# Attention block on eight cores: token mean and token copies placed behind the first tile's scores and exponentials, and the first tile's scores scaled in two halves

## The chip, the cores and the metric

The kernel runs on all 8 cores of one Trainium2 chip. Each core runs the same program on its own order of the images and writes one image of the output. The cores exchange nothing. The metric is the device time in microseconds of the slowest core.

## The reference, cut to what matters

Two blocks follow each other on x of shape (8, 256, 32, 32). The first is an attention with 64 inner channels over the 1024 positions of each image, its scores divided by a distance between positions, then a 256 x 256 map, a batch norm over all images, a residual and a relu. The second is a group norm, a full attention with 256 channels, a projection and a residual.

```python
q, k, v = Wq @ x, Wk @ x, Wv @ x               # q, k: 64 rows
relation = softmax((q.T @ k) / dist, axis=-1)  # 1024 x 1024 per image
u = Wu @ (relation @ v.T).T
x = relu(batch_norm(u) + x)                    # mean and variance over all 8 images
h = group_norm(x)
attn = softmax(q1.T @ k1 * C ** -0.5)          # second attention, own image only
out = x + proj_w @ (v1 @ attn.T) + proj_b
```

The batch norm needs the first attention of all 8 images, so each core computes it for all 8, and the second block for its own image.

## The kernel before, in words

**Tiles and steps.** The first block is cut into 64 tiles of 128 query positions, 8 tiles to an image. All engines run one loop over steps g = 0, 1, 2, ...; tables (V_SPLIT, TOK_LOAD, HI_AT, QK and others, lines 72 to 93) say at which step a piece of side work stands in each engine's own order. Every engine works strictly in its written order and waits on semaphores.

**One tile of the first block.** TensorE multiplies queries by keys into PSUM (`scores_0`, line 425: four matmuls, high and low part of the keys for each half of 512 keys). VectorE multiplies by the inverse distances, takes the row maximum (`scale_scores`, line 967: one multiply with running maximum over 128 x 1024, a read of the accumulator, a negation into neg_max). ScalarE takes the exponentials with neg_max as bias (`exponentials`, line 822). The weights must then be transposed: tiles 0 and 1 by TensorE (`turn_first`, line 487), with copies of the high part by ScalarE (`take_first_hi`, line 787) and of the low part by VectorE (`take_first_lo`, line 1006); from tile 2 on VectorE transposes 32 x 32 blocks (`turn_blocks`, line 993), four DMAs move quadrants (`move_quadrants`, line 340, on SP; for tile 2 ScalarE issues two of them, `move_late_quadrants`, line 794), ScalarE and GpSimd split into high and low part (`take_hi`, `take_lo`). `attend` (line 444) multiplies the transposed weights by the values.

**The values of image 0.** They are x itself, transposed (tokens), less a mean row. `centre` (line 527) makes this mean by a matmul of the first token chunk with a constant; VectorE copies it into shift (line 1076); GpSimd subtracts it from the tokens, two chunks at a time (`shift_tokens`, line 1264); ScalarE copies the high part (`split_v`, line 772); GpSimd makes the low part (`split_v_lo`, line 1273); `attend` of tile 0 waits for all four pairs one after the other, GpSimd issuing the four shifts before the four low parts.

**The start.** TensorE runs 16 warm-up matmuls, projects queries and keys of the first half of image 0 (`project_qk(0, 0)`), runs WARM_HALF = 8 more warm-up matmuls, projects the second half, then runs `centre`, which waits for the first token load, and then enters the loop. ScalarE copies the keys (`take_k`), the queries (`take_q`), and doubles the keys onto the lower partitions (`double_k0`, line 829), then runs `split_v(0, 0)` and `split_v(0, 1)` ahead of its loop, so ahead of the first exponentials; pairs 2 and 3 stand at steps 0 and 1. VectorE makes the low parts of the keys (`take_k_lo`) and queries, copies the mean and then scales tile 0.

**SP's queue.** SP issues in order: the query and key weights, four pieces of x of image 0, the inverse distances of tile 0 (line 317), tokens (line 318), the other constants with the identity matrix (line 320, waited for by the scaling of tile 1 and by the transposes of tile 0), tokens (line 322), the two weights wv and wu (lines 324 and 325), then x of image 1 (`load_x`, line 352, each half behind the projection that frees its buffer), the parameters (line 366), and the loop of moves and loads. wv and wu are used by `fold(0)` at step 7.

The few lines that fix the order at the start:

```python
V_SPLIT = {(0, 2): 0, (0, 3): 1}               # line 80: (image, pair): step
project_qk(0, 1)                               # line 631, TensorE
centre()
for g in range(TILES + A_LAG + 1):
...
for h in range(2):                             # line 843, ScalarE, ahead of its loop
    split_v(0, h)
```

Of the kernel before, what the change touches and what calls it, by code (L numbers as in the profile page):

```python
# [16 lines left out]
ALU = mybir.AluOpType  # L17
# [6 lines left out]
P = 128  # L24
B, C, SIDE = 8, 256, 32
# [3 lines left out]
HALF = N // 2  # L29
# [3 lines left out]
LOWEST = -3.4028235e38  # L33
SCALE1 = C ** -0.5
COUNT = B * N
TILES = B * NT
# [6 lines left out]
WARM_LAYER = 4  # L43
WARM_HALF = 8
Z_SLOTS = 10
# [22 lines left out]
def at_step(table, g):  # L68
# [10 lines left out]
           for b in range(1, B) for p in range(NT // 2)}  # L79
V_SPLIT = {(0, 2): 0, (0, 3): 1}  # L80
V_SPLIT |= {(b, p): NT * (b - 1) + (6 if b == 1 else 5) + p for b in range(1, B) for p in range(NT // 2)}
# [21 lines left out]
def attention_blocks(nc, x, x_tok, wqk_t, wu0_t, wv0, qkv_w, wp_t_in, params, consts, out):  # L103
# [3 lines left out]
    with ExitStack() as ctx:  # L107
        def sb(name, shape, dt=F32):
            return ctx.enter_context(nc.sbuf_tensor(name, shape, dt))
# [4 lines left out]
        def sem(name):  # L114
            return ctx.enter_context(nc.semaphore(name))

        def sems(name):
# [50 lines left out]
        row_max = sb("row_max", [P, NT])  # L168
        neg_max = sb("neg_max", [P, NT])
        row_sum = sb("row_sum", [P, NT])  # L170
        inv_sum = sb("inv_sum", [P, NT])
# [42 lines left out]
        pt_lo_dve = sem("pt_lo_dve")  # L214
        first_turned, first_hi, first_lo = (
            sem(s) for s in ("first_turned", "first_hi", "first_lo"))
        last_turned, last_hi, last_lo = (sem(s) for s in ("last_turned", "last_hi", "last_lo"))
# [25 lines left out]
        def half(h):  # L243
            return slice(h * HALF, (h + 1) * HALF)
# [62 lines left out]
        def _(sp):  # L307
            def load_first_x(h):
# [14 lines left out]
                .then_inc(tok_loaded[1], 16)  # L323
            sp.dma_start(wv_raw, by_rows(wv0)).then_inc(w0_loaded, 16)
            sp.dma_start(wu_t, by_rows(wu0_t)).then_inc(w0_loaded, 16)

            def double_k1(part):
# [36 lines left out]
            for h in range(2):  # L364
                load_x(1, h)
            sp.dma_start(par[:, :, :].rearrange("p n k -> p (n k)"), params).then_inc(par_loaded, 16)
            for g in range(TILES + 1):
# [31 lines left out]
        def _(pe):  # L399
# [25 lines left out]
            def scores_0(n):  # L425
# [10 lines left out]
                for i in range(4):  # L436
                    part, h = (i % 2, i // 2) if n == 0 else (i // 2, i % 2)
                    if n == 0:
                        pe.wait_ge((k0_hi_twice, k0_lo_twice)[part], h + 1)
                    last = mm(s_ps[n % 2][:, h, :], qs[:, b % 2, rows(t)],  # L440
                              kt[:, 2 * (b % 2) + part, half(h)], part == 0, part == 1)
                last.then_inc(scores[0], 1)

# [187 lines left out]
            project_qk(0, 1)  # L631
            centre()
            for g in range(TILES + A_LAG + 1):
                if g < TILES:
                    scores_0(g)
                if g == W0_FOLD:
                    fold(0)
# [122 lines left out]
        def _(act):  # L760
# [81 lines left out]
            take_q(0, 1)  # L842
            for h in range(2):
                split_v(0, h)

# [117 lines left out]
        def _(dve):  # L963
            def less_hi(o, whole, hi):
                return nc.vector.tensor_tensor(o, whole, hi.bitcast(F32), ALU.subtract)  # L965

            def scale_scores(n):

                t = n % NT
                if n == 0:  # L970
                    dve.wait_ge(dist_loaded, 16)
                if n == 1:
# [101 lines left out]
            take_k_lo(0, 1)  # L1074
            dve.wait_ge(shift_ps, 1)
            nc.vector.tensor_copy(shift[:, :], a_ps[:, 0, 0:C]).then_inc(shift_ready, 1)  # L1076
            for g in range(TILES + A_LAG + 1):
                if g < TILES:
                    scale_scores(g)
                if g == 0:  # L1080
                    take_q_lo(0, 1)
                if g in (1, 2):
# [294 lines left out]
```

## Time and profile before

| what | value |
|---|---|
| median of 3 runs | 427.67 us (411.21, 427.67, 429.62) |
| profiled execution, its own time | 411.11 us |
| its span on the slowest core (core 7) | 409.2 us |
| spans of the 8 cores | 404.3 to 409.2 us |
| TensorE matmul busy | 393.1 us (96%) |
| VectorE busy | 328.1 us (80%) |
| ScalarE busy | 285.2 us (70%) |
| GpSimd busy | 284.4 us (70%) |

The time of an execution is the slowest core's span and some 1.9 us around it. All times in rows are counted from the first instruction of that core. A busy share is a mean over the span; the first 30 us, in which the change lies, are not like the rest.

### The profile page before, as it was taken

The numbers are of one execution on the slowest core, as the hardware profiler recorded it, in microseconds if no ns is written. First come the engines' busy times: TensorE is split into PE (matmuls) and PEld (weight loads), VectorE is DVE, ScalarE is ACT, GpSimd is POOL, SyncE is SP. The second block draws the span as 40 slices with busy tenths as digits, with TensorE's granted clock in tenths as the row PEclk, the third lists the DMA queues.
The fourth block names the chain that finished last, engine by engine and source line by source line (L and its number), as shares of the span: only waits on it lengthen the run. The fifth ranks groups of instructions, "written<-read, shape, count | busy, mean of one in ns | idle before, by whom it ended". The sixth has DMA issues, their size and how long they took to land.

```text
span 409.2 us, 6681 instructions; the slowest of 8 cores (404.3 to 409.2 us)
## 1 busy us (share of the span) xinstructions
PE 393.1 (96%) x2196; PEld 331.4 (81%) x2196; DVE 328.1 (80%) x534; ACT 285.2 (70%) x518; POOL 284.4 (70%) x203
## 2 busy tenths in 40 slices
PE   8598999999999999999999999999998999999996
PEld 8367767877887888788778878988887987888996
DVE  0569899979989898898899889979976268688853
ACT  2674798699789868877996898588857325435551
POOL 0453699999999998997998999889957310012330
PEclk9989999999999999999999999999999999999999
DMA  7927849846974885697469646855774000025532
GB/s 179 302 53 191 235 105 267 217 119 145 272 202 104 223 242 129 139 256 198 102 147 278 195 107 153 222 114 125 158 204 103 2 0 2 0 59 113 129 88 78
DMA packets 48978, 60.94 MB, mean 149 GB/s; under 512 B 5424, under 2 KB 43824, under 8 KB 48560
## 3 DMA queue, kind: packets, MB, share of 16 engines
q1 hardware_dynamic: 48368, 59.99, 57.4%
q10 hardware_dynamic: 576, 0.52, 0.4%
q8 instruction: 18, 0.29, 0.3%
q14 instruction: 16, 0.13, 0.1%
HBM read 19.60 MB, written 1.05 MB: 50 GB/s over the span
## 4 chain that ended last, share of the span: by engine, by line
PE 60%; DVE 18%; DMA 7%; ACT 5%; issue 5%; SPq 2%; POOL 1%; DVEq 0%; ACTq 0%
PE a_ps L401 32%; PE m_ps L401 14%; PE s_ps L401 13%; DVE turned L1001 7%; DMA pt<-turned 4%; DVE pexp L980 4%; DMA tok<-x_tok_dram 3%; ACT pexp L825 2%; SPq L300 2%; PE s_ps L574 1%; DVE qs L965 1%; DVE neg_max L1219 1%; DVE z_diff L1028 1%; ACT pexp L907 1%; POOL tok L1269 1%
## 5 line engine op out<-in xcount | busy, mean ns | idle before, releaser
L1284 POOL TENSOR_TENSOR pt_lo<-pt,pt_hi 128x1024 fp32r<-128x1024 f32 (+2 forms) x48 | 110.0, 2292 | 53.7 <-ACT pt_hi L763 53.2
L1001 DVE STREAM_TRANSPOSE turned<-pexp 128x1024 f32<-128x1024 f32 x69 | 142.3, 2062 | 3.2 <-ACT pexp L907 3.2
L401 PE MATMUL a_ps<-v,pt_hi 128*128 128x512 f32 (+1 forms) x416 | 137.3, 377 | 2.9 <-DVE z_diff L1028 1.3
L401 PE MATMUL a_ps<-v,pt_lo 128*128 128x256 f32 x376 | 98.7, 281 | 0.0
L825 ACT ACTIVATE pexp<-pexp,neg_max 128x1024 f32<-128x1024 f32 x64 | 73.8, 1153 | 27.6 <-DVE neg_max L985 27.5
L401 PEld LDWEIGHTS a_ps<-v,pt_hi 128*128 128x128 f32 x416 | 75.7, 189 | 18.1 <-POOL pt_lo L1284 2.5
L980 DVE CUSTOM_DVE_ANT_0 pexp<-s_ps,fixed 128x1024 f32<-128x1024 f32 x64 | 77.9, 1217 | 5.1 <-PE s_ps L401 5.0
L401 PE MATMUL s_ps<-kt,qs 128*128 128x512 f32 x256 | 75.3, 417 | 1.8 <-DVE row_max L980 1.3
L401 PEld LDWEIGHTS a_ps<-v,pt_lo 128*128 128x128 f32 x376 | 71.2, 189 | 2.6
L1284 POOL TENSOR_TENSOR in_lo<-pt,in_hi 128x1024 fp32r<-128x1024 f32 x21 | 50.5, 2406 | 23.8 <-ACT in_hi L763 23.8
L763 ACT ACTIVATE pt_hi<-pt 128x1024 fp32r<-128x1024 f32 (+4 forms) x55 | 51.4, 947 | 21.5 <-DMA pt<-turned 21.2
L401 PE MATMUL a_ps<-v,in_hi 128*128 128x512 f32 (+1 forms) x176 | 61.2, 388 | 0.0
L401 PEld LDWEIGHTS s_ps<-kt,qs 128*128 128x128 f32 x256 | 48.0, 190 | 16.3 <-issue 7.0
L1269 POOL TENSOR_TENSOR tok<-tok,shift 128x512 f32<-128x512 f32 x32 | 41.6, 1303 | 16.3 <-DVE shift L1076 15.2
L1028 DVE SCALAR_TENSOR_TENSOR z_diff<-a_ps,inv_sum,z 128x256 f32<-128x256 f32 x62 | 30.0, 484 | 23.3 <-ACT gram_w L813 20.6
L1294 POOL TENSOR_TENSOR z<-z_diff,gram_w 128x256 fp32r<-128x256 f32 x62 | 46.4, 748 | 0.0
L401 PE MATMUL a_ps<-v,in_lo 128*128 128x256 f32 x168 | 43.9, 281 | 0.0
L1276 POOL TENSOR_TENSOR v<-tok,v 128x512 fp32r<-128x512 f32 x32 | 41.4, 1296 | 0.0
L401 PEld LDWEIGHTS a_ps<-v,in_hi 128*128 128x128 f32 x176 | 32.5, 188 | 6.6 <-issue 0.3
L401 PEld LDWEIGHTS m_ps<-z 128*128 128x128 f32 x256 | 34.8, 189 | 2.9 <-issue 0.8
L401 PE MATMUL m_ps<-z 128*128 128x260 f32 x256 | 36.1, 283 | 0.4 <-DVE qs L965 0.4
L763 ACT ACTIVATE in_hi<-pt 128x1024 fp32r<-128x1024 f32 x21 | 22.2, 1058 | 18.9 <-DMA pt<-turned 18.9
(141 smaller groups left out, 551.5 us busy)
## 6 DMA issues: line engine op xcount, KB each, us to landing
pt<-turned SPq DMA_DIRECT2D x272, 128.0 KB, 2.7
tok<-x_tok_dram SPq DMA_DIRECT2D x16, 512.0 KB, 6.5
x_raw<-x_dram SPq DMA_DIRECT2D x14, 512.0 KB, 5.8
kt<-kt SPq DMA_DIRECT2D x6, 512.0 KB, 4.8
x_raw<-x_dram SPq DMA_DIRECT2D x4, 256.0 KB, 6.3
tok<-qkv_w_dram SPq DMA_DIRECT2D x1, 768.0 KB, 6.3
out_dram<-u SPq DMA_DIRECT2D x3, 256.0 KB, 2.3
fixed<-consts_dram SPq DMA_DIRECT2D x1, 576.0 KB, 11.8
```

Of the source, the lines that this page charges most:

```text
L300: engine.dma_start(pt[:, slot, i, :, :].rearrange("p a c -> p (a c)"), turned_32[i * QUAD:(i + 1) * QUAD, slot, :, :, :] .rearrange("r q a ...
L401: return nc.tensor.matmul(o, a, b, start=start, stop=stop)
L574: last = nc.tensor.transpose(s_ps[0][:, i % 2, rows(part)], z[:, n % Z_SLOTS, first:first + P].bitcast(F32), ident)
L763: return nc.scalar.activation(o, i, ACT.Copy)
L825: nc.scalar.activation(pexp[:, n % 2, :], pexp[:, n % 2, :], ACT.Exp, bias=neg_max[:, t:t + 1], accum_out=row_sum[:, t:t + 1])\
L980: nc.vector.tensor_tensor_reduce(out=pexp[:, n % 2, :], in0=s_ps[n % 2][:, :, :].rearrange("p h n -> p (h n)"), in1=inv_dist[:, first:firs ...
L1001: nc.vector.transpose(turned_32[:, slot, :, :, :].rearrange("p q a c -> p a q c"), pexp[:, n % 2, :].rearrange("p (a r q) -> p a q r", a=N ...
L1028: nc.vector.scalar_tensor_tensor(z_diff[:, n % 2, :] if is_wide(0, n) else low, a_ps[:, n % 2, 0:C], inv_sum[:, t:t + 1], tile[:, Z_HI:Z_H ...
L1269: nc.gpsimd.tensor_tensor(tok[:, chunks, :], tok[:, chunks, :], shift[:, :].unsqueeze(1).broadcast_to([P, 2, C]), ALU.subtract).then_inc(t ...
L1276: nc.gpsimd.tensor_tensor(v[:, b % 2, chunks, C:2 * C], tok[:, chunks, :], v[:, b % 2, chunks, 0:C].bitcast(F32), ALU.subtract)\
L1284: nc.gpsimd.tensor_tensor(by_quadrants(pt_lo, layer, n, part), by_chunks(layer, n, part), by_quadrants(pt_hi, layer, n, part).bitcast(F32) ...
L1294: nc.gpsimd.tensor_tensor(low, z_diff[:, n % 2, :], z_rest[:, n % 2, :], ALU.add)\
```

## The change: what it does

TensorE's `centre` moves from ahead of the loop to behind the scores of tile 0. VectorE's copy of the mean moves behind the scaling of tile 0. ScalarE's copies of the tokens move: pairs 0, 1 and 2 to step 1 (behind the exponentials of tile 1), pair 3 to step 2 (behind those of tile 2 and the four query and key copies of image 1). The scaling of tile 0 is done in two halves of 512 keys, the first of which waits only for the first two score matmuls; a small maximum joins the halves. The loads of wv and wu move behind those of x of image 1 in SP's order. WARM_HALF falls from 8 to 6 matmuls.

```diff
-WARM_HALF = 8
+WARM_HALF = 6
-V_SPLIT = {(0, 2): 0, (0, 3): 1}
+V_SPLIT = {(0, 0): 1, (0, 1): 1, (0, 2): 1, (0, 3): 2}
...
-            sp.dma_start(wv_raw, by_rows(wv0)).then_inc(w0_loaded, 16)
-            sp.dma_start(wu_t, by_rows(wu0_t)).then_inc(w0_loaded, 16)
...
             for h in range(2):
                 load_x(1, h)
+            sp.dma_start(wv_raw, by_rows(wv0)).then_inc(w0_loaded, 16)
+            sp.dma_start(wu_t, by_rows(wu0_t)).then_inc(w0_loaded, 16)
...
+                    if n == 0 and part == 1 and h == 0:
+                        last.then_inc(first_scores, 1)
...
             project_qk(0, 1)
-            centre()
             for g in range(TILES + A_LAG + 1):
                 if g < TILES:
                     scores_0(g)
+                if g == 0:
+                    centre()
...
-            for h in range(2):
-                split_v(0, h)
...
+            def scale_first(h):
+                if h == 0:
+                    dve.wait_ge(dist_loaded, 16)
+                    dve.wait_ge(first_scores, 1)
+                else:
+                    dve.wait_ge(scores[0], 1)
+                first = (SIDE - ROWS_PER_TILE) * SIDE + h * HALF
+                nc.vector.tensor_tensor_reduce(
+                    out=pexp[:, 0, half(h)], in0=s_ps[0][:, h, :],
+                    in1=inv_dist[:, first:first + HALF], scale=1.0, scalar=LOWEST, op0=ALU.mult,
+                    op1=ALU.max, accum_out=first_max[:, h:h + 1]).then_inc(first_scaled, 1)
+
+            def first_shift():
+                dve.wait_ge(first_scaled, 2)
+                nc.vector.tensor_tensor(row_max[:, 0:1], first_max[:, 0:1], first_max[:, 1:2],
+                                        ALU.max).then_inc(scaled, 1)
+                dve.wait_ge(scaled, 1)
+                nc.vector.tensor_scalar(neg_max[:, 0:1], row_max[:, 0:1], -1.0, None, ALU.mult)\
+                    .then_inc(shifts[0], 1)
...
-            dve.wait_ge(shift_ps, 1)
-            nc.vector.tensor_copy(shift[:, :], a_ps[:, 0, 0:C]).then_inc(shift_ready, 1)
             for g in range(TILES + A_LAG + 1):
-                if g < TILES:
+                if g == 0:
+                    scale_first(0)
+                    scale_first(1)
+                    first_shift()
+                elif g < TILES:
                     scale_scores(g)
                 if g == 0:
+                    dve.wait_ge(shift_ps, 1)
+                    nc.vector.tensor_copy(shift[:, :], a_ps[:, 0, 0:C]).then_inc(shift_ready, 1)
                     take_q_lo(0, 1)
```

## Rows read from the trace of the kernel before

**Rows 1.** Chain of waits, core 7, first 29 us: start us, us, what.

```profile
3.15 0.43 SPq L317
...
3.62 10.74 DMA tok<-x_tok_dram
...
15.65 2.53 POOL tok L1269 x2
...
18.20 0.63 ACT v L763
...
25.07 1.25 ACT pexp L825 x2
```

**Rows 2.** Timeline of TensorE, core 7: start us, us, line, operands, xcount [idle before].

```profile
8.79 1.95 PE L401 MATMUL s_ps<-token_mean 128*128 128x128 f32 x16
...
14.76 2.21 PE L401 MATMUL s_ps<-kt,qs 128*128 128x512 f32 x8
20.02 1.97 PE L496 MATMUL a_ps<-fixed,pexp 128*128 128x128 f32 x8 [3.05 <-ACT pexp L825]
...
25.03 1.04 PE L496 MATMUL s_ps<-fixed,pexp 128*128 128x128 f32 x8
```

**Rows 3.** Timeline of ScalarE, core 7.

```profile
12.50 0.59 ACT L763 ACTIVATE kt<-m_ps 64x512 fp32r<-64x512 f32 x1 [1.12 <-PE m_ps L401]
13.12 1.36 ACT L763 ACTIVATE kt<-kt 64x512 fp32r<-64x512 f32 x2
...
26.23 1.06 ACT L763 ACTIVATE pt_hi<-s_ps 128x512 fp32r<-128x512 f32 x2
```

**Rows 4.** Timeline of VectorE, core 7.

```profile
13.12 0.69 DVE L965 TENSOR_TENSOR kt<-m_ps,kt 64x512 fp32r<-64x512 f32 x1 [2.09 <-ACT kt L763]
15.15 0.42 DVE L1076 COPY shift<-a_ps 128x256 f32<-128x256 f32 x1 [1.33 <-PE a_ps L401]
16.20 1.23 DVE L980 CUSTOM_DVE_ANT_0 pexp<-s_ps,fixed 128x1024 f32<-128x1024 f32 x1 [0.63 <-PE s_ps L401]
...
17.47 0.15 DVE L985 TENSOR_SCALAR neg_max<-row_max 128x1 f32<-128x1 f32 x1
17.66 0.68 DVE L965 TENSOR_TENSOR qs<-m_ps,qs 64x512 fp32r<-64x512 f32 x1
...
28.11 1.99 DVE L1001 STREAM_TRANSPOSE turned<-pexp 128x1024 f32<-128x1024 f32 x1
```

**Rows 5.** Timeline of SP's queue, core 7.

```profile
4.10 0.96 SPq L320 DMA_DIRECT2D fixed<-consts_dram  x1
...
8.99 3.84 SPq L355 DMA_DIRECT2D x_raw<-x_dram  x2
```

**Rows 6.** DMA issues, core 7: out<-in, queue, count, KB each, us to landing.

```profile
fixed<-consts_dram SPq DMA_DIRECT2D x1, 576.0 KB, 11.8
fixed<-consts_dram SPq DMA_DIRECT2D x1, 512.0 KB, 8.6
```

**Rows 7.** Windows, core 7: stretch, length, PE, PEld, DVE, ACT, POOL busy, clock, DMA share.

```profile
20.00:21.00 1.00, 0.98 (x5) 0.98 (x6) 0.00 (x0) 0.49 (x1) 1.00 (x2) 0.50 0.19 64
```

**Rows 8.** Timelines of core 1, then core 3, then core 7: VectorE's first block transpose, one projection.

```profile
29.63 2.00 DVE L1001 STREAM_TRANSPOSE turned<-pexp 128x1024 f32<-128x1024 f32 x1
88.43 1.88 PE L401 MATMUL m_ps<-x_raw,wqk_raw 128*128 128x512 f32 x4
...
27.11 2.00 DVE L1001 STREAM_TRANSPOSE turned<-pexp 128x1024 f32<-128x1024 f32 x1
85.51 1.96 PE L401 MATMUL m_ps<-x_raw,wqk_raw 128*128 128x512 f32 x4
...
88.34 1.98 PE L401 MATMUL m_ps<-x_raw,wqk_raw 128*128 128x512 f32 x4
```

**Rows 9.** Spans and granted clock of cores.

```profile
core 1: 408.1 us, clock 0.987
...
core 3: 404.3 us, clock 0.996
```

More of the change, by code:

```diff
@@ L169, in attention_blocks @@
         neg_max = sb("neg_max", [P, NT])
+        first_max = sb("first_max", [P, 2])
         row_sum = sb("row_sum", [P, NT])
@@ L214, in attention_blocks @@
         pt_lo_dve = sem("pt_lo_dve")
-        first_turned, first_hi, first_lo = (
-            sem(s) for s in ("first_turned", "first_hi", "first_lo"))
+        first_turned, first_hi, first_lo, first_scores, first_scaled = (
+            sem(s) for s in ("first_turned", "first_hi", "first_lo", "first_scores",
+                             "first_scaled"))
         last_turned, last_hi, last_lo = (sem(s) for s in ("last_turned", "last_hi", "last_lo"))
@@ L965, in less_hi @@
                 return nc.vector.tensor_tensor(o, whole, hi.bitcast(F32), ALU.subtract)
+            def scale_first(h):
[16 more added lines that the diff above has]
+                    .then_inc(shifts[0], 1)
             def scale_scores(n):
                 t = n % NT
-                if n == 0:
-                    dve.wait_ge(dist_loaded, 16)
                 if n == 1:
```

## The prediction, made blind

> **What bounds the kernel now.** I read the table of engines first: TensorE's 96% say that most of the span is its own work, so that a change of the start pays only if the whole later stream moves forward with it. Next I read the chain of waits over the first 29 us. The reader is to see that it doesn't run through the first scores but through the token mean: a token load issued at 3.62 that lands 10.74 us later, at 14.36, the mean, GpSimd's token shifts, a token copy on ScalarE that ends at 18.83, and only then the first exponentials [rows 1]. The timelines of the engines tell why. TensorE has the mean's matmul ahead of the scores, which begin at 14.76 [rows 2], though the keys' doubling ends at 13.12 + 1.36 = 14.48 and its first half long before [rows 3]; VectorE has neg_max of tile 0 at 17.47 + 0.15 = 17.62 [rows 4], and ScalarE still sits behind the token copy for 1.2 us. TensorE then idles 3.05 us ahead of the transposes of tile 0, which take 1.97 us where those of tile 1 take 1.04 [rows 2]; the granted clock in that stretch is 0.50 [rows 7], the lower of its two levels, 1.2 instead of 2.4 GHz.
>
> Last I compared cores, to learn what a later start costs. VectorE's first block transpose (tile 2) starts at 29.63 on core 1 and at 27.11 on core 3, 2.52 us apart; a projection some 59 us later at 88.43 and 85.51, 2.92 apart [rows 8]; the spans end 3.8 apart [rows 9]. What the start gains is passed on whole: nothing behind it absorbs it.
>
> **The change part by part**, on core 7.
>
> *Fewer warm-up matmuls.* Eight (16 records) take 1.95 [rows 2], so two take 0.49 at most; less the overlap with what follows I take 0.45. The second projection's end, at which ScalarE's key copy starts (12.50 [rows 3]), becomes 12.05, as x of image 0 is already there. Its copy (0.59) ends at 12.64, the low part on VectorE (0.69 [rows 4]) at 13.36, the two doublings (1.36 [rows 3]) at about 14.05. The query copy, 0.59 as its twin, ends at 14.65.
>
> *Scores ahead of the mean.* The two matmuls of the first half run straight behind the projection. The last one of the second half waits for the last doubling, 14.05, and ends near 14.5 (eight take 2.21 [rows 2], 0.28 each, and some drain). The mean's matmul then meets the token load's landing, 14.36, so that it comes hardly later than before; the scores of tile 1 follow from about 14.8. All tokens still wait for it: centre, shift, scores of tile 1 are queued behind it on TensorE.
>
> *Scaling in halves.* No row shows this form with 512 columns. Its cost lies between 0.62 (half of 1.23, no fixed part) and 1.23 (no shorter at all) [rows 4]; I take 0.70, next to the subtraction that reads 512 columns of PSUM in 0.69 [rows 4]. With its accumulator read some 0.8. VectorE is free at 13.36 and the distances landed at 3.15 + 8.6 = 11.75 [rows 1, 6], so the first half runs 13.4 to 14.2, the second from 14.55 to 15.35. The joining maximum is new (0.15 as the negation [rows 4], and a wait), then the negation: neg_max at 15.7 instead of 17.62, 1.9 earlier. At the two ends of the price it would be 15.6 and 16.3 (then the first half, ending at 14.75, holds the second back as well).
>
> *Exponentials of tile 0.* No token copy stands ahead any more: start 15.75 instead of 18.83, 3.1 earlier, end 1.25 later at 17.0 [rows 1]. The transposes also wait for the identity, landed at 4.10 + 11.8 = 15.9 [rows 5, 6], and for shift: VectorE copies it behind neg_max, 15.7 + 0.42 = 16.2 [rows 4]. Both are covered by 0.8 us; past that, each microsecond costs one.
>
> *Transposes of tile 0.* From 17.0 instead of 20.02. TensorE idled 3.05 us ahead of them; now about 1.0 (scores of tile 1 end near 16.0). I take it that the clock stays up: 1.04 instead of 1.97 [rows 2], 0.9 more. ScalarE's two copies of the high part (0.53 each [rows 3]) run 17.6 to 18.75.
>
> *Tile 1.* VectorE: shift to 16.2, query low part 0.68 to 16.9, scaling 1.23 and negation to 18.35 [rows 4]. The exponentials start when the copies end, 18.8, and end at 20.05.
>
> *The token copies come due here.* Three of 0.63 [rows 1] run 20.05 to 21.95. Their tokens are there: GpSimd shifts a pair in 2.53 / 2 = 1.27 [rows 1], from 16.25, so the third by 20.05. VectorE meanwhile takes two low parts of 0.69 and scales tile 2, ready near 21.3. So the copies hold the exponentials of tile 2 back by 0.65: they start at 21.95 instead of 25.07 [rows 1], 3.1 earlier. Copies of tile 1's high part, low parts and the first block transpose follow in the old order, so that this starts at 25.0 instead of 28.11 [rows 4].
>
> *The fourth copy* stands ahead of ScalarE's two DMA issues for tile 2. Its predecessors end some 0.35 before the block transpose does, so its 0.63 delay two of four quadrant moves, and the exponentials of tile 3 behind them, by 0.3. I count this as lost: 3.1 - 0.3 = 2.8. GpSimd's four low parts now end near 28.6 as they wait for that copy; tile 0's product with the values starts near 27.1 and asks for the fourth pair 2 us later, so 0.5 us cover it. SP's wait for the second of them (token load of image 1) ends near 23.8, ahead of the first quadrant moves at 27.
>
> *Loads.* x of image 1 was issued at 8.99 behind wv and wu [rows 5]; it now has 512 KB less ahead of it, and even before, the DMA engines had emptied by 20 to 21 (share 0.19 [rows 7]). The weights are issued near 13, land by then, and are used at step 7. Nothing gained, nothing lost.
>
> **Sum.** 411.11 - 2.8 = 408.3 us. 411.11 is the profiled execution, its span 409.2 and 1.9 around it. It agrees with the lowest of the three runs, 411.21, not with their median, 427.67, which is 4% higher; the forecast is for the level of the profile.
>
> **A rule weighed.** Rows 7 show TensorE at 0.50 behind an idle stretch of 3.05 us [rows 2, 7], and my sum removes that stretch. The Trainium skill ("TensorE: Matmul & The Clock Gate", section "What's actually happening") says that the gate looks at the engine on a clock of its own that doesn't begin with the kernel. By this rule one and the same schedule can keep the clock on one core and lose it on the next, and the time would be that of the unluckiest core: the first rival's, not 408.3. Core 7's rows alone can't tell.
>
> **Rivals.**
>
> *The clock falls all the same.* Small idle stretches are left (about 1.5 us between the two halves of the scores, 1.0 ahead of the transposes) and there are two warm-up matmuls fewer. For it: rows 7. Against: the longest idle stretch shrinks from 3.05 to 1.5 at most. Price: 0.9 on the transposes, and by the same ratio 1.1 more on tile 2's scores [rows 2]; 0.65 of these lies beneath the token copies on ScalarE. So 0.9 to 1.4 is left: 409.2 to 409.7.
>
> *The mean or the identity is late.* If the token load or the identity lands more than 0.8 later than on core 7 in this trace, transposes and scores of tile 1 wait as they did. Half of the gain goes: about 409.7.
>
> *Given back to the moves (slower).* An earlier stream brings the quadrant moves of image 0 onto other loads than now. From the first block transpose to the projection core 7 takes 88.34 - 28.11 = 60.23, core 3 58.40 [rows 4, 8]: 1.8 us were lost in this way. From there to the end core 7 takes 409.2 - 88.34 = 320.9, core 3 318.8 [rows 8, 9]: 2.1 more. If a collision of that size, 3.9 in all, comes to the slowest core on top of what it has, the time is 408.3 + 3.9 = 412.2. It decides from 2.8 us on. Against: core 7 is the worst of these cores in both stretches already.
>
> *The gain is larger.* Core 7's 1.8 in the first stretch disappears, and the die's slowest core now is another one with a gain of its own above 2.8: 406.5.
>
> **How the numbers follow.** Forecast 408.3: 0.52 (407.2 to 409.1). Clock: 0.18. Mean late: 0.08. Given back: 0.12. Larger: 0.10. The range from 405.9 to 411.4 holds the forecast, the first two rivals, the larger gain and the milder part of the give-back. About 2%, 8 us, is what a measurement of this kernel tells from no change: 402.9 and 419.3 are the bounds. No case here reaches them; what is left for either side is what I have not thought of, 0.03 each.
>
> **What would show each step.** Right: first exponentials near 15.8, transposes of tile 0 near 17.0 in 1.04 with the granted clock at 1.0 from 17 to 22; three token copies ahead of the exponentials of tile 2, which start near 22; the first block transpose near 25; the same offset at a projection near 85. Wrong: the clock at 0.50 anywhere from 14 to 24; the second half's scaling starting much after 14.6; shift later than 17; a wait of the product of tile 0 for GpSimd's low parts; a distance from the block transpose to that projection well above 60.2.

## The result, and the profile after

| | kernel before | changed kernel |
|---|---|---|
| executions of this comparison, us | 411.21, 412.03, 413.61, 427.67, 429.62, 453.89 | 406.99, 408.06, 423.5, 425.35, 426.33, 448.8 |
| median of all six | 420.64 | 424.43 |
| profiled execution, its own time | 411.11 | 408.06 |
| span of the slowest core there | 409.2 (core 7) | 406.3 (core 3) |

The ratio is 0.9877, with a 95% interval from 0.9834 to 0.992: 5.1 us less (3.3 to 6.8). It compares the undisturbed executions, those up to 413.61; in the others of the changed kernel some cores ran at a mean granted clock of 0.82 to 0.93. The forecast, 408.3 after 411.11, is a ratio of 0.9932. It meets the profiled execution, 408.06, and lies outside the interval of the ratio: the gain was larger than forecast. Two repeats below give 3.9 and 2.8 us.

Cores of the changed kernel: span and mean granted clock of the slowest and of the fastest (before: [rows 9]).

```profile
core 3: 406.3 us, clock 0.994
...
core 7: 402.0 us, clock 1.000
```

First the core that was worked through ahead, core 7. The timeline of its engines: start us, us, engine and line, operands, count, [idle before and what ended it]. It answers to [rows 2 to 5].

```profile
12.10 0.59 ACT L767 ACTIVATE kt<-m_ps 64x512 fp32r<-64x512 f32 x1 [0.68 <-PE m_ps L402]
...
13.40 0.50 PE L402 MATMUL s_ps<-kt,qs 128*128 128x512 f32 x1 [0.87 <-ACT kt L767]
13.45 0.69 DVE L977 CUSTOM_DVE_ANT_0 pexp<-s_ps,fixed 128x512 f32<-128x512 f32 x1
...
14.47 0.64 PE L402 MATMUL a_ps<-tok,token_mean 128*128 128x256 f32 x2
14.67 0.69 DVE L977 CUSTOM_DVE_ANT_0 pexp<-s_ps,fixed 128x512 f32<-128x512 f32 x1 [0.53 <-PE s_ps L402]
14.76 1.28 PE L402 MATMUL s_ps<-kt,qs 128*128 128x512 f32 x4
...
15.60 0.15 DVE L987 TENSOR_SCALAR neg_max<-row_max 128x1 f32<-128x1 f32 x1
15.67 0.41 DVE L1105 COPY shift<-a_ps 128x256 f32<-128x256 f32 x1
15.79 1.15 ACT L829 ACTIVATE pexp<-pexp,neg_max 128x1024 f32<-128x1024 f32 x1 [1.09 <-DVE neg_max L987]
...
17.08 1.09 PE L499 MATMUL a_ps<-fixed,pexp 128*128 128x128 f32 x8 [1.04 <-ACT pexp L829]
...
18.74 1.15 ACT L829 ACTIVATE pexp<-pexp,neg_max 128x1024 f32<-128x1024 f32 x1
...
19.88 1.66 ACT L767 ACTIVATE v<-tok 128x512 fp32r<-128x512 f32 x3
...
20.93 0.15 DVE L1006 TENSOR_SCALAR neg_max<-row_max 128x1 f32<-128x1 f32 x1
...
21.44 1.14 ACT L829 ACTIVATE pexp<-pexp,neg_max 128x1024 f32<-128x1024 f32 x1
...
24.46 2.00 DVE L1022 STREAM_TRANSPOSE turned<-pexp 128x1024 f32<-128x1024 f32 x1
...
26.01 0.62 ACT L767 ACTIVATE v<-tok 128x512 fp32r<-128x512 f32 x1
...
26.50 0.66 ACTq L302 DMA_DIRECT2D pt<-turned  x1
...
83.31 1.98 PE L402 MATMUL m_ps<-x_raw,wqk_raw 128*128 128x512 f32 x4
```

The reader is to see the order: scaling of the first half (13.45), mean (14.47) while VectorE is still at the halves, neg_max at 15.60, exponentials at 15.79 instead of 18.83, transposes at 17.08 in 1.09 instead of 20.02 in 1.97, the three token copies between the exponentials of tiles 1 and 2, the block transpose at 24.46 instead of 28.11 [rows 1, 2, 4]. On this core the start gained 3.65 us, and the projection moved from 88.34 to 83.31 [rows 8]. SP's queue shows the new order, x of image 1 ahead of the weights (before: [rows 5]):

```profile
9.03 3.38 SPq L354 DMA_DIRECT2D x_raw<-x_dram  x2
12.46 0.64 SPq L365 DMA_DIRECT2D u<-wv_dram  x1
```

The slowest core, core 3, is another story. Its timeline:

```profile
15.16 0.81 PE L402 MATMUL a_ps<-tok,token_mean 128*128 128x256 f32 x2 [0.87 <-DMA tok<-x_tok_dram]
15.44 1.15 ACT L829 ACTIVATE pexp<-pexp,neg_max 128x1024 f32<-128x1024 f32 x1 [1.09 <-DVE neg_max L987]
15.50 2.17 PE L402 MATMUL s_ps<-kt,qs 128*128 128x512 f32 x4
17.47 1.80 PE L499 MATMUL a_ps<-fixed,pexp 128*128 128x128 f32 x8
...
22.50 1.13 ACT L829 ACTIVATE pexp<-pexp,neg_max 128x1024 f32<-128x1024 f32 x1
25.51 2.00 DVE L1022 STREAM_TRANSPOSE turned<-pexp 128x1024 f32<-128x1024 f32 x1
...
27.07 0.62 ACT L767 ACTIVATE v<-tok 128x512 fp32r<-128x512 f32 x1
27.55 1.28 SPq L302 DMA_DIRECT2D pt<-turned  x2
27.55 1.45 ACTq L302 DMA_DIRECT2D pt<-turned  x2
...
86.20 1.98 PE L402 MATMUL m_ps<-x_raw,wqk_raw 128*128 128x512 f32 x4 [0.85 <-DVE gram L1067]
```

Its exponentials of tile 0 start earlier than on core 7 (15.44), yet its transposes start later and take 1.80, the scores of tile 1 take 2.17 instead of 1.28, and the block transpose comes 1.05 later. The window from 16 to 18 us says why: core 3's row first, then core 7's (length; busy time and count of PE, PEld, DVE, ACT, POOL; granted clock; DMA share; GB/s).

```profile
16.00:18.00 2.00, 2.00 (x7) 1.51 (x7) 1.28 (x3) 0.68 (x2) 1.49 (x2) 0.50 1.01 413
...
16.00:18.00 2.00, 0.96 (x10) 0.92 (x9) 1.94 (x4) 1.25 (x3) 1.83 (x2) 1.00 1.01 397
```

Core 3's TensorE was at 0.50, the 1.2 GHz level; core 7's at 1.00, 2.4 GHz. Ahead of that core 3 had stood 0.87 us waiting for the token load, which landed at 15.11 there; on core 7 the mean began at 14.47 without that wait. Its chain of waits (start us, us, what) runs through that landing, the mean, the slow scores and the slow transposes; the halves and the exponentials of tile 0 are not on it:

```profile
3.63 11.48 DMA tok<-x_tok_dram
...
15.16 0.81 PE a_ps L402 x2
15.97 1.71 PE s_ps L402 x4
17.68 1.61 PE a_ps L499 x8
...
21.03 1.56 ACT v L767 x3
22.59 1.13 ACT pexp L829 x2
```

All eight timelines and windows read in this way: cores 0, 1, 5 and 7 kept the clock at 1.00 from 14 to 28 us and start the block transpose at 24.46 to 25.00, 24.77 in the mean; cores 2, 3, 4 and 6 lost it between 14 and 20 and start at 25.42 to 25.88, 25.60 in the mean. The groups lie only 0.83 apart because those that lost the clock had started earlier. Counted from each core's own exponentials of tile 0 to its block transpose, the four that kept it take 8.67 to 8.78, the four others 9.87 to 10.24, so 1.1 to 1.6 more. In r1, a repeat below, it is 8.67 to 8.69 against 10.09 to 11.34.

What goes with the loss is the wait for the token load. Cores 1 and 7 did not wait for it and core 0 for 0.21 us; cores 2, 3, 4 and 6 waited 0.86 to 1.05. In r1 the cores that lost the clock waited 0.83 to 1.62, the others 0 to 0.76. The wait alone does not decide it, though. Here is the mean's matmul of core 5, which kept the clock, then of core 6, which lost it:

```profile
15.80 0.70 PE L402 MATMUL a_ps<-tok,token_mean 128*128 128x256 f32 x2 [0.85 <-DMA tok<-x_tok_dram]
...
15.44 0.70 PE L402 MATMUL a_ps<-tok,token_mean 128*128 128x256 f32 x2 [0.86 <-DMA tok<-x_tok_dram]
```

Both had idled 0.88 and 0.23 to 0.24 us before, core 5 some 0.36 later than core 6. From the first exponentials to the block transpose core 5 takes 8.78, core 6 9.87. So a late load that leaves the clock up costs 0.1 against core 7's 8.67, and the lost clock 1.1. Before, every core lost it somewhere from 14 to 26 us, core 1, the latest of [rows 8], for the whole of 18 to 26.

Averaged over the eight cores, the exponentials of tile 0 moved from 18.93 to 15.79, the block transpose from 28.09 to 25.19 (2.9 earlier), the projection near 85 from 87.00 to 84.77 (2.2), and the end of the span from 407.31 to 404.23 (3.1). So in the mean what the start gained was passed on whole, as forecast from [rows 8, 9], though single cores scatter around it by 2 us either way.

### The profile page after: what moved, and what is told of

Read it like the earlier page. It is cut to its first block, busy times and chain, and to the rows that moved or that the text cites. A ratio compares the mean times of both kernels' runs of the same rounds, so it can differ in the third digit from the quotient of the medians.

```text
span 406.3 us, 6676 instructions; the slowest of 8 cores (402.0 to 406.3 us)
## 1 busy us (share of the span) xinstructions
PE 392.5 (97%) x2192; PEld 330.6 (81%) x2192; DVE 328.4 (81%) x537; ACT 284.6 (70%) x518; POOL 284.3 (70%) x203
## 3 DMA queue, kind: packets, MB, share of 16 engines
HBM read 19.60 MB, written 1.05 MB: 51 GB/s over the span
## 4 chain that ended last, share of the span: by engine, by line
PE 56%; DVE 20%; DMA 8%; ACT 7%; issue 6%; SPq 3%; POOL 0%; DVEq 0%; ACTq 0%
PE a_ps L402 29%; PE m_ps L402 13%; PE s_ps L402 12%; DVE turned L1022 8%; DVE pexp L1001 5%; DMA pt<-turned 5%; DMA tok<-x_tok_dram 3%; ACT pexp L829 2%; SPq L302 2%; PE s_ps L577 1%; DVE qs L967 1%; DVE neg_max L1244 1%; DVE z_diff L1049 1%; ACT pexp L909 1%; ACT gram_w L817 1%
## 5 line engine op out<-in xcount | busy, mean ns | idle before, releaser
L1001 DVE CUSTOM_DVE_ANT_0 pexp<-s_ps,fixed 128x1024 f32<-128x1024 f32 x63 | 76.6, 1216 | 5.6 <-PE s_ps L402 5.4
L402 PE MATMUL s_ps<-kt,qs 128*128 128x512 f32 x256 | 76.7, 421 | 3.6 <-DVE row_max L1001 1.3
```

The source lines that it names most:

```text
L402: return nc.tensor.matmul(o, a, b, start=start, stop=stop)
L1001: nc.vector.tensor_tensor_reduce(out=pexp[:, n % 2, :], in0=s_ps[n % 2][:, :, :].rearrange("p h n -> p (h n)"), in1=inv_dist[:, first:firs ...
```

## The experiments

The table holds all runs: the ratio to the kernel before, timed beside it on the same chip, with its 95% interval, and the start of the first block transpose in the profiled execution, mean over the eight cores (lowest to highest). The kernel before stood at 28.09 (27.11 to 29.63), the changed one at 25.19 (24.46 to 25.88) in the profiles compared above.

| run | what | ratio (95%) | block transpose, us |
|---|---|---|---|
| e1_after_again | changed kernel, again | 0.9906 (0.9872 to 0.9940) | |
| e2_before_again | kernel before, as a candidate | 1.0002 (0.9982 to 1.0022) | 28.83 (27.57 to 30.63) |
| e3_after_filled | changed, waits filled | 0.9904 (0.9870 to 0.9938) | 24.65 (24.39 to 25.15) |
| e4_before_filled | before, waits filled | 0.9980 (0.9961 to 1.0000) | 28.04 (27.40 to 29.31) |
| p1_halves_only | before + halves | 1.0003 (0.9981 to 1.0024) | 28.32 (27.32 to 29.57) |
| p2_whole_scaling | changed, no halves | 0.9937 (0.9908 to 0.9966) | 25.25 (24.27 to 26.23) |
| p3_weights_ahead | changed, weights ahead of x | 0.9911 (0.9877 to 0.9945) | 25.02 (23.93 to 25.74) |
| p4_copies_only | before + moved token copies | 0.9977 (0.9953 to 1.0001) | 27.61 (26.56 to 28.84) |
| q1_mean_only | before + moved mean | 1.0035 (1.0014 to 1.0056) | 29.84 (28.72 to 30.81) |
| q2_mean_and_copies | before + both | 0.9924 (0.9901 to 0.9946) | 25.46 (25.01 to 25.80) |
| q3_after_thin | changed, thinner loads | 0.9900 (0.9860 to 0.9939) | 25.43 (24.62 to 26.16) |
| q4_before_thin | before, thinner loads | 0.9973 (0.9953 to 0.9992) | 28.47 (27.48 to 29.52) |
| r1_after_third | changed kernel, a third time | 0.9931 (0.9904 to 0.9958) | 25.11 (24.31 to 26.27) |
| r2_third_later | changed, third copy later | 0.9929 (0.9904 to 0.9953) | 24.91 (24.15 to 26.19) |
| r3_after_warm8 | changed, WARM_HALF = 8 | 0.9924 (0.9901 to 0.9947) | 25.00 (24.01 to 26.04) |

### Both kernels again, and both with the clock held up

e1 and e2 are the two kernels unchanged. e3 and e4 put idle-time matmuls (those of `keep_warm`, into a PSUM bank that is written over before it is read) where TensorE waits: ten in the changed kernel, seventeen in the one before.

```diff
+            def fill_wait(times):
+                for _ in range(times):
+                    mm(a_ps[:, 1, 0:P], token_mean[:, :], token_mean[:, :], True, True)
...
+                    if n == 0 and h == 1:
+                        fill_wait((2, 1)[part])
...
                 if g == 0:
+                    fill_wait(4)
                     centre()
...
                 if g == 1:
+                    fill_wait(3)
                     turn_first(0)
```

(In the kernel before: fill_wait(7) ahead of `centre`, fill_wait(10) ahead of `turn_first(0)`.)

> The changed kernel as it is, more executions. Theory A (the start moves by 2.8 to 3.1 us on a mean core, and what comes on top is that the slowest of eight cores draws a milder penalty from the granted clock): block transpose of tile 2 at 24.4 to 26.0 us on all cores, mean near 25.2; slowest core 3 to 5 us below before, ratio 0.988 to 0.993. Rival B (the 1.2% measured is a gain of its own, in a place later than the start): the ratio stays at 0.988 or below and the distance from the block transpose to the end is shorter than before by 2 us. Rival C (scatter of few runs): ratio 0.992 to 0.994.

> The kernel before, unchanged, against itself, for another set of eight cores and of whole executions. Theory A: the cores lose the granted clock at other places than in the first profile, the block transpose of tile 2 is spread over 2 us or more (27.0 to 29.7), and the slowest core of an execution varies by 2 us or more with it; ratio 0.996 to 1.004. Rival B or C: spans of the slowest core within 1 us of 409.2.

> The changed kernel with ten more warm-up matmuls (results unused) in TensorE's waits: two and one ahead of the second half's scores of tile 0, four ahead of the mean, three ahead of the transposes of tile 0. Theory A: the granted clock stays at 1.0 from 12 to 28 us on all cores, transposes of tile 0 take 1.09 or less everywhere, block transpose of tile 2 at 24.4 to 25.1 on all cores, slowest core 1 to 2 us below the changed kernel's, ratio 0.984 to 0.989. Rival: the fillers hold the mean or the transposes back, block transpose at 25.5 or later, ratio as the changed kernel's or above.

> The kernel before with seven more warm-up matmuls ahead of the mean and ten ahead of the transposes of tile 0 (results unused), nothing else changed: the clock alone. Theory A: granted clock 1.0 throughout, transposes of tile 0 in 1.09, block transpose at 27.0 to 27.6 on all cores instead of 27.1 to 29.6, slowest core 1.5 to 2.5 us lower, ratio 0.994 to 0.997. If the clock had no part in the result: ratio 1.000, block transposes as before.

The changed kernel again gave 0.9906, 3.9 us. With its waits filled, the clock stood at 1.00 on all eight cores; core 6, its slowest, in the window from 12 to 18 us (columns as above):

```profile
12.00:18.00 6.00, 5.32 (x35) 4.43 (x34) 4.33 (x10) 3.29 (x6) 1.48 (x2) 1.00 0.97 308
```

Transposes of tile 0 took 1.04 on every core and the block transpose started at 24.65, 0.5 earlier than without filling. But the time was the same, 0.9904 against 0.9906, and the mean end of the cores 405.19 in the profiled execution. The fillers have a price of their own: from the first exponentials to the block transpose e3 takes 9.12 in the mean, where the cores that kept the clock without fillers take 8.70. The kernel before with its waits filled: 0.9980, the transposes in 1.09 instead of 1.57 in the mean, and the block transpose at 28.04; the clock stood at 1.00 on seven cores, and on core 5, which waited 2.23 us for the token load, it fell to 0.50 from 16 to 18 us. There the first exponentials and the block transpose stand 8.34 to 8.36 apart on every core, where the kernel before takes 9.15 in the mean. So the clock explains where single cores stand at the block transpose. Holding it up was worth 0.8 us (0 to 1.6) in the kernel before and nothing that was measured in the changed one. As the two filled kernels are still 3.4 us apart at the block transpose, and 0.9980 against 0.9904 in time, the change's gain is not the clock's.

### One part alone, one part taken back

p1 adds `scale_first` and `first_shift` to the kernel before, and nothing else. p2 takes them out of the changed kernel. p3 puts the two weights back ahead of x of image 1. p4 gives the kernel before the new places of the token copies only. The edits of p1 (p2 is its reverse on the changed kernel), p4 and p3, in this order:

```diff
                 if g == 0:
+                    scale_first(0)
+                    scale_first(1)
+                    first_shift()
+                elif g < TILES:
-                if g < TILES:
                     scale_scores(g)
```

```diff
-V_SPLIT = {(0, 2): 0, (0, 3): 1}
+V_SPLIT = {(0, 0): 1, (0, 1): 1, (0, 2): 1, (0, 3): 2}
...
             take_q(0, 1)
-            for h in range(2):
-                split_v(0, h)
```

```diff
                 .then_inc(tok_loaded[1], 16)
+            sp.dma_start(wv_raw, by_rows(wv0)).then_inc(w0_loaded, 16)
+            sp.dma_start(wu_t, by_rows(wu0_t)).then_inc(w0_loaded, 16)
...
-            sp.dma_start(wv_raw, by_rows(wv0)).then_inc(w0_loaded, 16)
-            sp.dma_start(wu_t, by_rows(wu0_t)).then_inc(w0_loaded, 16)
```

> The kernel before with the scaling of tile 0 in halves and nothing else: the mean still stands ahead of the scores, the token copies ahead of the exponentials. Theory A (the gain of the change is the token mean and the token copies that leave the way of the first exponentials): nothing gained, block transpose of tile 2 at 27.5 to 29.5 us, mean near 28.5, ratio 0.998 to 1.002. Rival D (the halves carry the gain): neg_max 0.5 us earlier or more and ratio below 0.997.

> The changed kernel with tile 0 scaled whole again, the rest of the change kept. Theory A: first exponentials 0.3 to 0.6 us later than with halves (near 16.3), block transpose at 25.5 to 26.0 on the mean, ratio 0.991 to 0.994. Rival D: most of the gain is gone, ratio above 0.995.

> The changed kernel with the loads of wv and wu back ahead of x of image 1, the rest of the change kept. Theory A: nothing changes, block transpose near 25.3 on the mean, projection of image 1's first half at most 0.5 us later, ratio 0.989 to 0.992. Rival E (the loads' order carries part of the gain, as the projection of image 1 now stands earlier and waits for x): TensorE waits for x of image 1 near 19 to 20 us, transposes of tile 1 come later than 22.5, block transpose 0.5 us later or more, ratio above 0.993.

> The kernel before with ScalarE's token copies alone moved to steps 1 and 2; the mean still stands ahead of the scores, the scaling is whole. Theory A: first exponentials follow neg_max directly, near 18.3 instead of 19.3; the copies then stand ahead of the exponentials of tile 2; block transpose 0.5 to 1.2 us earlier than before, 27.3 to 28.0 on the mean, ratio 0.996 to 0.999. Rival F (the copies carry the gain, the mean's place doesn't matter): block transpose 2 us earlier or more, ratio below 0.994.

The halves alone do nothing (1.0003): exponentials of tile 0 start at 19.23 in the mean, as they stand behind the token copies. Taken out of the changed kernel, the block transpose stays at 25.25 against 25.19. Core 0 without halves, VectorE and ScalarE in the timeline:

```profile
11.54 0.59 ACT L765 ACTIVATE kt<-m_ps 64x512 fp32r<-64x512 f32 x1 [0.68 <-PE m_ps L402]
...
14.24 1.23 DVE L1001 CUSTOM_DVE_ANT_0 pexp<-s_ps,fixed 128x1024 f32<-128x1024 f32 x1 [1.38 <-PE s_ps L402]
...
15.69 1.15 ACT L827 ACTIVATE pexp<-pexp,neg_max 128x1024 f32<-128x1024 f32 x1 [1.56 <-DVE neg_max L1006]
```

From the key copy to the exponentials it is 15.69 - 11.54 = 4.15; with halves, on core 7, 15.79 - 12.10 = 3.69. The halves save 0.46 there. On core 3 above one sees why little of it arrives: the transposes come behind the mean and the scores of tile 1, and not behind the exponentials. The ratio, 0.9937, doesn't tell some tenths of a microsecond from none. The weights' order does nothing that can be measured (0.9911). The copies alone bring 0.9 us (0 to 1.9), with the block transpose at 27.61: as long as the mean's matmul stands ahead of the scores, a token load that lands late holds the scores of tile 0 themselves. On its slowest core, 3, the load landed at 16.05, and the chain runs on through mean and scores to the exponentials at 20.17.

### The mean alone, and mean with copies

```diff
             project_qk(0, 1)
-            centre()
...
                     scores_0(g)
+                if g == 0:
+                    centre()
...
-            dve.wait_ge(shift_ps, 1)
-            nc.vector.tensor_copy(shift[:, :], a_ps[:, 0, 0:C]).then_inc(shift_ready, 1)
...
                 if g == 0:
+                    dve.wait_ge(shift_ps, 1)
+                    nc.vector.tensor_copy(shift[:, :], a_ps[:, 0, 0:C]).then_inc(shift_ready, 1)
                     take_q_lo(0, 1)
```

q1 is this on the kernel before, q2 this with the copies of p4. q3 and q4 are the changed kernel and the one before with their loads of x of images 2 and 3 and of tokens of image 2 cut to an eighth of the columns; the rest of those buffers keeps what it held, so these images are not computed in full.

```diff
-                sp.dma_start(x_raw[:, h, :, :].rearrange("p k n -> p (k n)"), x[b, h])\
+                cols = P if b in (2, 3) else KC * HALF
+                sp.dma_start(x_raw[:, h, :, :].rearrange("p k n -> p (k n)")[:, 0:cols], x[b, h, :, 0:cols])\
...
-                sp.dma_start(tok[:, chunks, :].rearrange("p t c -> p (t c)"),
-                             x_tok[b, :, chunks.start * C:chunks.stop * C])\
+                cols = P if b == 2 else NT // 2 * C
+                sp.dma_start(tok[:, chunks, :].rearrange("p t c -> p (t c)")[:, 0:cols],
+                             x_tok[b, :, chunks.start * C:chunks.start * C + cols])\
```

> The kernel before with the token mean alone moved (its matmul behind tile 0's scores, its copy behind tile 0's scaling); the token copies stay ahead of the exponentials. Theory G (mean and copies gain only together, as either alone leaves the other in the way): the copies come later, as the mean does, first exponentials at 19.3 to 20.0 us, block transpose of tile 2 at 28.3 to 29.3 on the mean, ratio 0.999 to 1.003. Rival H (the mean's place carries the gain by itself): block transpose below 27, ratio below 0.996.

> The kernel before with the token mean and the token copies both moved; scaling whole, loads and eight warm-up matmuls as before. Theory G: block transpose at 25.2 to 26.0 on the mean, ratio 0.990 to 0.994, all but 0.5 us of the change's gain. Rival I (halves, loads and warm-up matmuls are needed beside them): block transpose above 26.5, ratio above 0.995.

> The changed kernel with the loads of x of images 2 and 3 and of the tokens of image 2 cut to an eighth (the results of these images are left wrong, all instructions stay). Theory J (part of the start's gain is given back where quadrant moves meet these loads, at the step from the transpose of tile 7 to 8 and from 13 to 14): these two steps take 3.9 and 5.3 us at most instead of 4.2 and 6.0 on the mean, and the projection near 84 comes 0.6 to 1.5 us earlier. Rival K (it is given back to TensorE's own stream, which is full from there): the steps stay at 4.1 to 4.4 and 5.8 to 6.2.

> The kernel before with the same loads cut to an eighth. Theory J: the two steps fall to 3.9 and 5.3 as well (from 4.4 and 5.5), and the distance to the changed kernel with thin loads, at the projection near 84 to 88, is the whole of the start's gain, 3.0 to 3.5 us on the mean. Rival K: the distance stays at 2.6 to 2.9.

The mean alone makes the kernel slower, 1.0035 (1.0014 to 1.0056), 1.4 us. The chain of waits of core 0 shows the mechanism: the shift is copied behind the scaling of tile 0, GpSimd's token shifts and ScalarE's token copies behind that, and the exponentials still stand behind the copies.

```profile
15.63 1.23 DVE pexp L981
...
16.97 0.43 DVE shift L1081
...
17.47 2.50 POOL tok L1270 x2
...
19.99 0.63 ACT v L764
...
20.62 1.14 ACT pexp L826 x2
...
21.80 1.97 PE a_ps L496 x8
```

Its TensorE timeline: an idle stretch of 4.97 us, then the transposes at the lower level, 1.97 on all eight cores.

```profile
21.80 1.97 PE L496 MATMUL a_ps<-fixed,pexp 128*128 128x128 f32 x8 [4.97 <-ACT pexp L826]
```

With both moves the ratio is 0.9924 (0.9901 to 0.9946), 3.1 us, and the block transpose stands at 25.46. One move costs 1.4, the other brings 0.9, together they bring 3.1: they are one change, and it is nearly all of the gain.

The thin loads tell of the moves. Each image's stream of block transposes hits loads in SP's queue. Core 4 of the changed kernel, ScalarE's copy and VectorE's transposes in the timeline near 80 us:

```profile
76.07 2.04 DVE L1022 STREAM_TRANSPOSE turned<-pexp 128x1024 f32<-128x1024 f32 x1
78.36 1.06 ACT L767 ACTIVATE in_hi<-pt 128x1024 fp32r<-128x1024 f32 x1 [3.31 <-DMA pt<-turned]
...
83.12 2.06 DVE L1022 STREAM_TRANSPOSE turned<-pexp 128x1024 f32<-128x1024 f32 x1
```

and the same core with thin loads:

```profile
74.84 2.08 DVE L1024 STREAM_TRANSPOSE turned<-pexp 128x1024 f32<-128x1024 f32 x1
75.28 1.06 ACT L769 ACTIVATE in_hi<-pt 128x1024 fp32r<-128x1024 f32 x1 [1.45 <-DMA pt<-turned]
...
80.04 2.06 DVE L1024 STREAM_TRANSPOSE turned<-pexp 128x1024 f32<-128x1024 f32 x1
```

The step takes 7.05 us with full loads and 5.20 with thin ones, and ScalarE's wait for the moves 3.31 against 1.45. But both kernels have it: from block transpose to projection the changed kernel takes 59.58 in the mean and 58.64 with thin loads, the kernel before 58.91 (59.24 in e2) and 58.47. The collisions scatter single cores by up to 2 us; the change doesn't add to them by more than some tenths.

### The third copy and the warm-ups

r1 repeats the changed kernel beside two edits of it.

```diff
-V_SPLIT = {(0, 0): 1, (0, 1): 1, (0, 2): 1, (0, 3): 2}
+V_SPLIT = {(0, 0): 1, (0, 1): 1, (0, 2): 2, (0, 3): 2}
```

```diff
-WARM_HALF = 6
+WARM_HALF = 8
```

> The changed kernel as it is, a third comparison. Theory L (the timed gain is the start's shift of 3.1 us, 0.75%, and scatter): ratio 0.990 to 0.994. Rival M (there is a further gain of 1 to 2 us behind the start): ratio 0.985 to 0.989.

> The changed kernel with the token copy of pair 2 moved one step on, to step 2 beside that of pair 3: two copies instead of three ahead of the exponentials of tile 2, two ahead of ScalarE's DMA issues. By the sum: exponentials of tile 2 up to 0.63 us earlier against those of tile 1 (2.1 to 2.3 after them instead of 2.7), block transpose as much earlier, then the two quadrant moves on ScalarE's queue and the exponentials of tile 3 0.5 us late, so that the stretch from the first to the second block transpose stays at 6.2 or grows to 6.5; ratio within 0.002 of the changed kernel's. If the copies cost nothing there: exponentials of tile 2 still 2.7 after those of tile 1.

> The changed kernel with eight warm-up matmuls between the two projections again, as before. By the sum: the second half's key copy on ScalarE starts 0.45 us later after the first half's (3.5 instead of 3.06 us), first exponentials near 16.2 instead of 15.8 and block transpose 0.3 to 0.45 later on cores whose clock stays up; ratio 0.991 to 0.993. Rival (the token load hides it, or the two matmuls keep the clock up on more cores and give it back): block transpose and ratio as the changed kernel's.

The third copy later brings the exponentials of tile 2 nearer to those of tile 1: 2.38 on core 7 instead of the 2.70 above (21.44 - 18.74). So it held them by 0.3, and the time doesn't tell the two apart (0.9929, 0.9931). With eight warm-ups the copies of the two halves' keys stand 3.50 apart instead of 3.06, the 0.44 that were worked out, but the block transpose isn't later (25.00) and the time no worse (0.9924). The first exponentials do stand later, at 16.07 in the mean against 15.79 and, in r1, 15.71. But only two cores lost the clock, and from there to the block transpose it takes 8.94 in the mean against 9.39 and 9.40. In this one profile what the two matmuls cost came back by the clock, which is the second half of the expectation's rival, so that taking them away shows no gain. No edit here is clearly faster than the changed kernel.

## Why the prediction was right where it was, and where it was wrong

**The chain: right.** The token mean with the copies behind it held the first exponentials, and only moving both frees them (q1, q2). The start as worked out for core 7 came out within 0.15 us up to the exponentials of tile 1: neg_max ended at 15.75 (15.7), exponentials at 15.79 (15.75), transposes at 17.08 (17.0), exponentials of tile 1 at 18.74 (18.8). The half scaling took 0.69 (0.70). What was not priced is that the parts don't add: the mean by itself is a loss.

**The hold of the three copies and the loss by the fourth: two terms that were mis-sized.** "So the copies hold the exponentials of tile 2 back by 0.65": three copies took 1.66, not 1.90, and neg_max of tile 2 ended at 21.08, so the hold was 0.36, and r2 measures 0.3. Exponentials of tile 2 at 21.44 instead of 21.95, block transpose at 24.46 instead of 25.0. "I count this as lost: 3.1 - 0.3": nothing was lost. On core 7 the transpose ended at 26.46 and ScalarE issued its moves at 26.50; on core 3 both queues issue at 27.55; and core 7's exponentials of tile 3 follow the block transpose by 3.54, before by 3.52. So on core 7, which lost the clock before and kept it after, the gain was 28.11 - 24.46 = 3.65, not 2.8.

**"I take it that the clock stays up", and the 0.9 counted for it: the step that failed.** It was wrong on four cores of eight, the slowest among them, at 1.1 to 1.6 us each from the first exponentials to the block transpose; the first rival had priced it at 0.9 to 1.4. In the mean over the cores the change won back almost nothing by the clock. The lost clock cost 9.15 - 8.35 = 0.80 per core before (8.35 is e4's) and 9.39 - 8.70 = 0.69 after. The 2.9 at the block transpose is the 3.14 of the first exponentials less 0.24 behind them: 0.35 lost to the three copies, 0.1 won by the clock.

Behind this stands a reading of one core. "The mean's matmul then meets the token load's landing, 14.36" holds for core 7, where it began at 14.47, the earliest; on the others it began at 15.00 to 15.80, and five of them idled 0.85 to 1.05 us for it. The second rival asked for a load more than 0.8 later than 14.36. That came on cores 2, 5 and 6, but by itself it cost 0.1 on core 5 and not half of the gain; it cost more where the clock went with it. Two errors of opposite sign, copies too dear and the clock too hopeful, thus stand in the profiled execution, and that 408.06 is near 408.3 is partly luck. The profile before was lucky too: the mean's matmul began at 14.54 in the mean there, at 15.21 in the changed kernel and in e2. From e2 to r1 the block transpose moved by 3.7.

**The rule weighed.** Most of the difference between the cores goes with the wait for the token load. Cores 5 and 6 are left, which idled alike, 0.36 us apart: the granted clock stayed at 1.00 on core 5 and was 0.56 on core 6 from 16 to 18 us. That is what the Trainium skill ("TensorE: Matmul & The Clock Gate", section "What's actually happening") lets one expect of a gate that looks on a clock of its own. The trace agrees on that, by one pair of cores. The time of 409.2 to 409.7 that was worked out for the first rival did not come, as the other terms were too dear by 0.85 on core 7.

**Warm-ups and halves.** 0.44 and 0.46 were there where they were made, and gone at the block transpose: the first given back by the clock (r3), the second because on most cores the transposes of tile 0 wait for the mean and TensorE's order (p2).

**Loads, covers, passing on: right.** The weights' order brought nothing that was measured (p3), GpSimd's shifts and the fourth copy were covered, and the start arrives at the end whole, in the mean over cores.

**The size in the end, and what stays open.** Three comparisons of the changed kernel give 5.1, 3.9 and 2.8 us, the first of two executions against three, the others of five against twenty and six against twelve. Weighted by their intervals, and taken as independent, that is a ratio of 0.9913, about 3.6 us (2.8 to 4.4). The forecast's 2.8 is its lower end. In these comparisons the kernel before ran from 410.21 to 414.99; to start from one, 411.11, was a second weakness: it hides what the slowest of eight cores is in the mean. The cores' block transposes also lie closer together now (24.46 to 25.88; before 27.11 to 29.63), so that the latest moved by 3.75 and the mean by 2.9; core 1's long stretch at the lower level has no like after the change. That the slowest core therefore gained more than the mean would fit the "larger" rival and the first ratio; but the latest at the block transpose is often not the slowest at the end, and no run here settles it. The five chances add up to 1.00, which leaves nothing for the 0.03 named for either side.

That a clock held up on all cores (e3) starts the block transpose 0.5 earlier and ends no earlier is left open too. In e1's timed executions cores with a mean clock of 0.9985 or more ended 0.8 earlier than the others, in r1's 1.2, in e3, where nearly all are such, none did. The collisions near 80 us are large enough to swallow 0.5, and e3's distance from block transpose to projection is longer, 60.11 against 59.58; more was not shown.

## What to carry to other kernels

Follow the chain of waits to the side work that stands in an engine's order ahead of the work that all else waits for, and move it together with everything that hangs on it: one half of such a move can be a loss. Work the start out on several cores, not on one, and ask of each stall whether the clock survives it on the unluckiest of them: here the wait for a load that came 0.7 us later than on the core worked through went with the loss of it on four. A gain of some tenths at the start vanishes in later scatter; 3 us arrived whole.

## What the runs showed of the hardware that was not expected

- In one execution of one program the granted clock fell to 0.50 on some cores and stayed at 1.00 on others, and which cores lose it changes from profile to profile (2, 3, 4 and 6; in r1 2, 4 and 5). On core 3 it fell after TensorE had stood idle for 0.88, 0.23 and 0.87 us; on core 7 it stayed up over 0.87, 0.23 and 1.04. The last stretch of core 7 stood behind the scores of tile 1, that of core 3 ahead of them.
- A load of 512 KB issued at the same moment (3.62 and 3.63 us) landed at 15.1 on core 3, and by 14.4, when its first weights were read, on core 7.
- Moves of 128 KB within the core's memory took longer beside loads of 512 KB in the same queue: ScalarE waited 3.31 us for them where it waited 1.45 with the loads cut to an eighth.
